# Both layer norms by block and batch, x reloaded during the last half, gates later in the first half, feed-forward products begun ahead of the router's end

### What is the reference?

```python
mod = (silu(c) @ wmod).reshape(2, 6, 1, 256)
sa, ca, ga, sb, cb, gb = mod[:, 0], ..., mod[:, 5]
ga = (2 * (ga >= 0) - 1) * maximum(abs(ga), 0.25)      # gb likewise
h = layernorm(x) * (1 + ca) + sa
x = x + ga * attn(h)     # gated delta rule, 32 value heads of 128, causal convolution of 4 taps
h = layernorm(x) * (1 + cb) + sb
x = x + gb * ffn(h)      # 8 experts of 176 features, top 2 by softmax, and a shared expert of 352
```

### Which lines change?

Layer norm, both times: the mean products wait for one block of 512 tokens, variances, roots and diagonals are done for one batch at a time, the scale is multiplied in together with the reciprocal root (8 instructions of 512 columns on VectorE), and ScalarE adds the shift and writes `hT`. In stage one, x is loaded in four blocks ahead of wmod, and the modulation products stand between the variance products and the diagonal's. Stage one no longer ends with a wait for the stores of the gates; stage two waits for them before it loads them. In the first pass of stage two alone, the steps `gates` and `decay` stand behind the convolution of q on ScalarE and VectorE. `gb` and `vT` now lie in one buffer `stash`, which takes x during the last pass; stage three finds it there. In stage three x is updated and centred by block, the hidden products of the first two feature tiles stand ahead of the wait for the router, and the loop over blocks and tiles is unrolled into one sequence of 56 steps for all engines, in which each step's down products come before the hidden products two steps later, across blocks too.

```diff
-        return [s for s in half_order(engine) if (self.bb if s[0] in STAGE_B else self.a)]
+        found = [s for s in half_order(engine) if (self.bb if s[0] in STAGE_B else self.a)]
+        if not self.bb and engine in ("act", "dve"):
+            first = [s for s in found if s[0] not in ("gates", "decay")]
+            at = first.index(("conv", "q")) + 1
+            return first[:at] + [s for s in found if s[0] in ("gates", "decay")] + first[at:]
+        return found
...
-        def ln_pe(pe, s, mean_w, src, xc_sq, diag, ps_mean, ps_var):
...
+        def ln_pe(pe, s, mean_w, src, xc_sq, diag, ps_mean, ps_var, ready, products=None):
...
+                ready(n)
...
+            for g in range(BATCH):
+                pe.wait_ge(s["sq"], (g + 1) * NBLK // BATCH)
+                for t in range(g * LN_T, (g + 1) * LN_T):
+                    for kt in range(KT):
+                        mm = nc.tensor.matmul(ps_var[:, g, t:t + 1], xc_sq[:, kt, t * P:(t + 1) * P], mean_w[:, 0:1],
+                                              start=(kt == 0), stop=(kt == KT - 1))
+                mm.then_inc(s["var"], 1)
+            if products:
+                products()
             for n in range(NBLK):
-                pe.wait_ge(s["sq"], n + 1)
-                for t in range(n * BLK // P, (n + 1) * BLK // P):
-                    for kt in range(KT):
...
-            mm.then_inc(s["var"], 1)
-            for n in range(NBLK):
-                pe.wait_ge(s["diag"], n + 1)
+                pe.wait_ge(s["diag"], n // (NBLK // BATCH) + 1)
                 nc.tensor.matmul(ps_mean[:, n, :], mean_w, diag[:, n * BLK:(n + 1) * BLK], start=True,
...
-        def ln_act(act, s, xc, xc_sq, small):
+        def ln_act(act, s, xc, xc_sq, small, shift):
...
-            act.wait_ge(s["ve"], 1)
-            nc.scalar.activation(small[:, 1], small[:, 0], ACT.Sqrt).then_inc(s["sd"], 1)
-        def ln_dve(dve, s, src, xc, diag, small, ps_mean, ps_var, shift, scale):
+            for g in range(BATCH):
+                act.wait_ge(s["ve"], g + 1)
+                at = slice(g * LN_T, (g + 1) * LN_T)
+                nc.scalar.activation(small[:, 1, at], small[:, 0, at], ACT.Sqrt).then_inc(s["sd"], 1)
             for n in range(NBLK):
-                dve.wait_ge(s["mean"], n + 1)
-                nc.vector.tensor_tensor(xc[:, :, n * BLK:(n + 1) * BLK], src[:, :, n * BLK:(n + 1) * BLK],
...
-            dve.wait_ge(s["var"], 1)
-            nc.vector.tensor_scalar(ve, ps_var[:, 0, 0:TOK // P], EPS_LN, None, ALU.add).then_inc(s["ve"], 1)
...
-            for t in range(TOK // P):
-                ins = nc.vector.tensor_scalar(diag[:, t * P:(t + 1) * P], ident, small[:, 1, t:t + 1], None, ALU.mult)
-                if t % (BLK // P) == BLK // P - 1:
-                    ins.then_inc(s["diag"], 1)
+                b = n // (NBLK // BATCH)
+                for kt in range(KT):
+                    act.wait_ge(s["xn"], KT * n + kt + 1)
+                    nc.scalar.activation(hT[:, kt, n * BLK:(n + 1) * BLK], xc[:, kt, n * BLK:(n + 1) * BLK],
+                                         ACT.Identity, bias=mod[:, shift, kt, b:b + 1]).then_inc(s["h"], 1)
...
+        def ln_centre(dve, s, n, src, xc, ps_mean):
...
+        def ln_dve(dve, s, xc, diag, small, ps_mean, ps_var, scale, between=None):
+            for g in range(BATCH):
+                at = slice(g * LN_T, (g + 1) * LN_T)
+                ve, sd = small[:, 0, at], small[:, 1, at]
+                dve.wait_ge(s["var"], g + 1)
...
+                for t in range(g * LN_T, (g + 1) * LN_T):
+                    ins = nc.vector.tensor_scalar(diag[:, t * P:(t + 1) * P], ident, small[:, 1, t:t + 1], float(DM),
+                                                  ALU.mult, ALU.mult)
+                ins.then_inc(s["diag"], 1)
+            if between:
+                between()
             for n in range(NBLK):
+                b = n // (NBLK // BATCH)
                 dve.wait_ge(s["wide"], n + 1)
-                nc.vector.scalar_tensor_tensor(xc[:, :, n * BLK:(n + 1) * BLK], xc[:, :, n * BLK:(n + 1) * BLK],
-                                               float(DM), ps_mean[:, n, :].unsqueeze(1).to_broadcast([P, KT, BLK]),
-                                               ALU.mult, ALU.mult).then_inc(s["xn"], 1)
-            dve.wait_ge(s["xn"], NBLK)
-            for kt in range(KT):
-                for b in range(BATCH):
-                    nc.vector.tensor_scalar(hT[:, kt, b * SEQ:(b + 1) * SEQ], xc[:, kt, b * SEQ:(b + 1) * SEQ],
-                                            mod[:, scale, kt, b:b + 1], mod[:, shift, kt, b:b + 1],
-                                            ALU.mult, ALU.add).then_inc(s["h"], 1)
+                for kt in range(KT):
+                    t = xc[:, kt, n * BLK:(n + 1) * BLK]
+                    nc.vector.scalar_tensor_tensor(t, t, mod[:, scale, kt, b:b + 1], ps_mean[:, n, :],
+                                                   ALU.mult, ALU.mult).then_inc(s["xn"], 1)
...
+                sp.dma_start(means, d_cst[:, 3]).then_inc(s_loadm, 16)
+                for n in range(NBLK):
+                    at = slice(n * BLK, (n + 1) * BLK)
+                    sp.dma_start(xT[:, :, at], d_x[:, :, at]).then_inc(s_loadx[n], 16)
+                sp.dma_start(ident, d_cst[:, 0]).then_inc(s_loadi, 16)
                 for dst, src in ((cT[:], d_c), (wmod[:], d_wmod)):
                     sp.dma_start(dst, src).then_inc(s_loadc, 16)
-                for dst, src in ((cst1[:], d_cst[:, 2:4]), (ident, d_cst[:, 0]), (xT[:], d_x)):
-                    sp.dma_start(dst, src).then_inc(s_loadx, 16)
-                for dst, src in ((wba[:], d_wba), (dt[:], d_dt.partition_broadcast(P)),
+                for dst, src in ((tri, d_cst[:, 2]), (wba[:], d_wba), (dt[:], d_dt.partition_broadcast(P)),
                                  (alog[:], d_alog.partition_broadcast(P)), (normw[:], d_norm)):
...
-                sp.wait_ge(s_rowsd, 48)
 
             @block.tensor
             def _(pe):
...
-                pe.wait_ge(s_ln["h"], KT * BATCH)
-                pe.wait_ge(s_load, 64)
+                def modulation():
...
+                def ready(n):
+                    if n == 0:
+                        pe.wait_ge(s_loadm, 16)
+                    pe.wait_ge(s_loadx[n], 16)
+                ln_pe(pe, s_ln, means, xT, xsq, diag, psA, psB, ready, modulation)
+                pe.wait_ge(s_load, 80)
+                pe.wait_ge(s_ln["wide"], NBLK)
                 for t in range(NT):
+                    if t % (BLK // P) == 0:
+                        pe.wait_ge(s_ln["xn"], KT * NBLK // BATCH * (t // LN_T + 1))
+                        pe.wait_ge(s_ln["h"], KT * (t * P // BLK + 1))
                     for kt in range(KT):
...
                         sp.dma_start(wo[b][:], d_wo[kh]).then_inc(ld_zo[b], 16)
                 blocks_step(Half(0, -1, bb=False))
                 sp.wait_ge(s_nl, 4)
-                sp.dma_start(gb[:].rearrange("p u t -> p (u t)"),
...
+                sp.dma_start(stash[:], d_x).then_inc(s_ldx3, 16)
 
 
...
-                pe.wait_ge(s_x1, KT * BATCH)
-                ln_pe(pe, s_ln2, means[:], x3, xsq, diag, psA, psB)
-                pe.wait_ge(s_ln2["h"], KT * BATCH)
+                ln_pe(pe, s_ln2, means, x3, xsq, diag, psA, psB, lambda n: pe.wait_ge(s_x1, KT * (n + 1)))
                 pe.wait_ge(s_ld3, 16 * 6)
                 for t in range(NT):
+                    if t % (BLK // P) == 0:
+                        pe.wait_ge(s_ln2["h"], KT * (t * P // BLK + 1))
...
+                def hidden(n):
+                    f, at = n % FT, starts[n // FT]
+                    if n >= 2:
+                        pe.wait_ge(s_g3, 2 * n - 2)
+                    else:
+                        pe.wait_ge(s_ln2["xn"], KT * NBLK)
+                    for w, ps in ((wg, pg[n % 2]), (wu, pu[n % 2])):
+                        for kt in range(KT):
+                            last = mm(ps, w[:, kt, f * P:(f + 1) * P], hT[:, kt, at:at + BLK],
+                                      start=(kt == 0), stop=(kt == KT - 1))
+                    last.then_inc(s_gu, 1)
+                def combine(n):
+                    f, at = n % FT, starts[n // FT]
+                    mm(pc[n % 2], expert16[:, f * P:(f + 1) * P], combT[:, at:at + BLK], start=True,
+                       stop=True).then_inc(s_pc, 1)
+                def down(n):
+                    f = n % FT
+                    pe.wait_ge(s_g3, 2 * n + 2)
+                    if f == 0 and n:
+                        pe.wait_ge(s_out, KT * (n // FT))
+                    for nt in range(KT):
+                        last = mm(py[nt], wd[:, f, nt * P:(nt + 1) * P], hid[n % 2][:],
+                                  start=(f == 0), stop=(f == FT - 1))
+                    last.then_inc(s_y3, 1)
+                hidden(0)
+                hidden(1)
...
-                pe.wait_ge(s_cv, 1)
```

(135 more changed lines are left out.)

109 lines of the change are left out of this document (21 added, 88 removed).

### Where does the old version spend its time?

One profiled execution on the slowest core, in us unless ns is written; L12 is line 12 of the kernel. 1 busy time (PEld: TensorE's weight loads), 2 busy tenths in 40 slices (PEclk: granted clock), 3 DMA queues, 4 the chain that ended last, 5 costly groups with the idle time before them and its releaser, 6 DMA issues. The chain is left out here.

```text
span 3607.4 us, 67592 instructions
## 1 busy us (share of the span) xinstructions
PE 2937.7 (81%) x22030; PEld 2051.7 (57%) x22030; DVE 2372.6 (66%) x5171; ACT 1900.2 (53%) x4529; POOL 1194.7 (33%) x1544
## 2 busy tenths in 40 slices
PE   5578888888887878887887878888888888768999
PEld 4356566656665656566665555665666566644343
DVE  3577777767677767676777777776767677533222
ACT  1366566656665656565665656665666566520010
POOL 0243334333333443344343334433333344300000
PEclk7699999989999999898999989998999899878999
DMA  1211111111111111111111111111111111120000
GB/s 50 66 44 44 44 42 33 43 42 44 40 41 39 44 45 44 45 44 43 33 44 44 44 44 38 36 43 42 44 40 41 39 44 38 20 88 0 6 6 12
DMA packets 461875, 142.28 MB, mean 39 GB/s; under 512 B 360089, under 2 KB 443289, under 8 KB 456628
## 3 DMA queue, kind: packets, MB, share of 16 engines
q1 hardware_dynamic: 461492, 137.43, 15.8%
HBM read 92.54 MB, written 44.83 MB: 38 GB/s over the span
## 5 line engine op out<-in xcount | busy, mean ns | idle before, releaser
L686 PE MATMUL pp<-hT,wq 128*128 128x512 f32 x1024 | 488.2, 616 | 22.9 <-DVE XI L1211 16.0
L1283 POOL TENSOR_SCALAR ff<-oss,rq 128x2 f32<-128x2 f32 x256 | 92.4, 361 | 881.2 <-ACT t L970 869.4
L1261 POOL TENSOR_TENSOR XI<-raw,XI 128x512 f16<-128x512 f32 x192 | 222.0, 1156 | 402.8 <-ACT XI L926 400.7
L783 PE MATMUL bk<-S,qk 128*128 128x256 f32 x512 | 190.1, 455 | 185.0 <-DVE S L1161 127.6
L686 PEld LDWEIGHTS pp<-hT,wq 128*128 128x128 f32 x1024 | 192.7, 198 | 238.0 <-issue 178.3
L1152 DVE SCALAR_TENSOR_TENSOR R<-bk,neg,vs 128x128 f32<-128x128 f32 x512 | 155.7, 346 | 258.0 <-PE bk L784 253.1
L794 PE MATMUL bk<-R,TT 128*128 128x128 f32 x1024 | 205.1, 333 | 103.9 <-ACT t L954 101.1
L815 PE MATMUL pp<-wz,hT 128*128 128x256 f32 x1024 | 273.7, 416 | 0.0
L794 PEld LDWEIGHTS bk<-R,TT 128*128 128x128 f32 x1024 | 170.8, 230 | 179.3 <-DVE R L1152 73.0
L954 ACT ACTIVATE t<-bk,eg 128x128 f32<-128x128 f32 x512 | 159.0, 361 | 214.7 <-DVE R L1152 214.7
L1181 DVE SCALAR_TENSOR_TENSOR on<-o,ff,zs 128x128 f32<-128x128 f32 x512 | 196.1, 429 | 113.1 <-POOL ff L1289 94.1
(11 more groups left out here) (214 smaller groups left out, 6935.5 us busy)
## 6 DMA issues: line engine op xcount, KB each, us to landing
gb<-gate_rows SPq DMA_DIRECT2D x32, 1024.0 KB, 6.1
n_rows<-gb SPq DMA_DIRECT2D x128, 256.0 KB, 2.3
wq<-in_wqkv SPq DMA_DIRECT2D x32, 512.0 KB, 3.2
wz<-in_wz SPq DMA_DIRECT2D x32, 256.0 KB, 3.2
wo<-in_wo SPq DMA_DIRECT2D x32, 256.0 KB, 4.0
block_inverses<-WH SPq DMA_DIRECT2D x64, 128.0 KB, 1.8
NB<-n_rows SPq DMA_DIRECT2D x32, 128.0 KB, 3.0
Tw<-block_inverses SPq DMA_DIRECT2D x256, 16.0 KB, 2.8
```

Of the source, the lines that this page charges most:

```text
L686: last = mm(ps[:], wq[a][:, kt, co:co + HD], hT[:, kt, at:at + BLK], start=(kt == 0), stop=(kt == KT - 1))
L783: mm(bk[:, 0:256], qk[b][:, 1, c * CH:(c + 1) * CH], S[:], start=True, stop=True)
L1261: g_.tensor_tensor(blocks(XI[l - 1], size, 0, 1, 0), XF[g].rearrange("p u (q e) -> p u q e", e=size), blocks(XI[l - 1], size, 0, 0, 0), AL ...
```

### How long did it take before?

| what | before |
|---|---|
| median of 3 runs | 3607.14 us (3599.48 to 3612.33) |
| the profiled execution's own time | 3609.0 us |
| its span in the trace | 3607.4 us |
| busy, share of the span | TensorE 81%, VectorE 66%, ScalarE 53%, GpSimd 33% |
| stage one (first instruction of stage two) | 0 to 93.9 us |
| first pass of stage two: first projection, first decay step | 100.6 us, 103.6 us |
| stage three, up to the first hidden product | 3205.9 to 3280.8 us |
| stage three, 4 blocks of 14 feature tiles | 3280.8 to 3602.7 us |
| one feature tile of it in the chain | 3.43 + 0.32 + 1.91 = 5.66 us |
| granted TensorE clock, share of full: 0 to 21, 21 to 51.6, 51.6 to 98 us | 1.00, 0.83, 0.51 |
| the same: 230 to 3100, 3206 to 3281, 3281 to 3607 us | 0.91, 0.66, 0.99 |
| all loads of stage three landed | by about 3228 us |

### What was expected?

Three places were said to count, stage one as a serial chain, with 31 full passes unchanged. Gains of 16 + 2.5 - 6 + 27 + 6.6 = 46 us gave 3561 us, range 3545 to 3581.

### Did it help?

Run time went down by 0.9%.

| | before | after |
|---|---|---|
| median of 6 runs each | 3606.92 us (3599.48 to 3615.05) | 3578.08 us (3566.24 to 3581.78) |
| span of the profiled execution | 3607.4 us | 3575.7 us |
| ratio, 95% interval | | 0.991 (0.9889 to 0.9931) |

A forecast was written before the change was run, and what follows sets the result against it.

The forecast's parts named there:

- the head of stage three: Start of stage three: no wait for x, norm by blocks, two hidden tiles under the router; first down product 27 us earlier.
- forecast 19: Stage three: norm by blocks overlaps update, centring and roots with TensorE; with no wait for x, logits start 19 us earlier.
- the 13.27, at 0.52, that the forecast kept: Stage three: the logits themselves were expected to take 13.27 us, as before.
- 6.6 us at the ends of token blocks: Stage three's loop: TensorE waits about 2.2 us at each of four block ends; three go, saving 6.6 us.
- the forecast's way to the slower side: Unrolled loop: instruction fetching adds 1 us to each of 56 steps of 5.66 us, giving 3617 us; chance of slower 0.02.
- 18.5 us in stage one: Stage one: gate products start 16 us earlier, and not waiting for the stores' landing gives 2.5 us.
- The gate products were expected at 36 us: Stage one: gate products begin after the first batch, near 36 us instead of 51.62, 16 us earlier.
- not near 5: Stage one: with x loaded ahead, the mean products can start near 5 us instead of 20.95.
- the closing wait: End of stage one: not waiting for the stores' landing gives 2.5 us.
- the first pass loses: First pass of stage two: decay step of 4.29 us now stands before the norm of k, which comes 6 us later.
- I give them no change: Stage two: the 31 full passes keep their order, so no change in their time was expected.

### Why was the prediction right and wrong?

The forecast was 3561 us, range 3545 to 3581; measured were 3578.08 us, inside, with 28.8 us gained where 46 were summed up. The range was wide enough for this; the sum was not right.

**The main cause: the head of stage three.** In the traces, the way from that stage's start to the first down product fell from 84.5 to 55.4 us. With stage three changed alone the kernel took 3581.5 us against 3609.8 us before on the same chip, the whole gain; with stages one and two changed alone it took 3608.0 us, a ratio of 0.9993 (0.998 to 1.0005). The forecast put 27 us on this stretch, and it gave 29.0, in three parts. The wait of 7.84 us for the loads of x and the mean matrix is gone and the norm runs by blocks, which together brought the logits from 43.9 to 26.5 us after the stage's start (17.4 us, forecast 19). The logits themselves took 9.88 us, at a granted clock of 0.72, instead of the 13.27, at 0.52, that the forecast kept. And with the two tiles of hidden products put back behind the router the first down product came 8.3 us later, though 3.0 us of that came back, because the clock had then risen before the loop.

**Misread: 6.6 us at the ends of token blocks.** The forecast took the 2.2 us between the last combine product and the down product behind silu and the two multiplications, as the chain of waits shows them, for idle TensorE. The chain follows one branch; TensorE did the down products of the tile before in that time. Its own timeline in the kernel before shows it:

```profile
3358.03 0.38 PE L1401 MATMUL psB<-combT,expert 27*128 x1
3358.35 1.98 PE L1409 MATMUL psB<-hid,wd 128*128 128x512 f32 x4
3360.63 1.55 PE L1409 MATMUL psB<-hid,wd 128*128 128x512 f32 x3 [0.30 <-DVE hid L1488]
```

Idle were 0.30 us at each of the four ends. Behind each of the three inner ends a pair of hidden products also took 3.63 us instead of 3.43, as the chain of the kernel before shows:

```profile
3362.61 3.43 PE psA L1399 x8
...
3366.36 3.63 PE psA L1399 x8
```

The last end lost its idle time too, since silu had waited for the combine product and now waits only for the hidden products ahead of it. In all the ends gave 2.3 us, not 6.6: with the change whole but its hidden products behind the router, where the clock had risen in time, the stretch from the first down product to the end took 314.7 us against 317.0 before. With the whole change it took 317.7, because its start at a low clock (3.78 us for down products of 1.98, 4.66 us for hidden products of 3.43) cost 3.0 us. This term was wrong outright. The loop written out in full cost nothing for fetching: its tiles take 5.66 us as before and TensorE was busy for all of 290 us in it, so the forecast's way to the slower side did not occur.

**Right in sum by luck: 18.5 us in stage one.** Measured were 18.0. The gate products were expected at 36 us and came at 44.10, 8 us late. ScalarE's first instruction waited for wmod until 15.59 us and held up the squares, for which TensorE stood idle 1.70 us; the mean products started at 6.68 us and not near 5; the variance products took 10.46 us instead of 8.86, while the granted clock fell to 0.50; and the small steps on VectorE that finish the modulation vectors (2.6 us, from 38.48 us on) still stood ahead of the multiplications. That the gate products then took 7.33 us at a granted clock of 1.00 instead of 13.45 at 0.52, which no term of the forecast had, and that the closing wait was worth 4.3 us (from their end to stage two 28.9 us before, 24.6 after) and not 2.5, made up for it. In four other traces of the same stage the gain was 13.5 to 16.5 us.

**Right: the first pass loses.** 6 us were forecast. From the start of stage two to the second weight load it lost 7.3 us in the first pair of traces and 5.9 in the second. With the steps `gates` and `decay` put back in their old place, the norm of k came 29.0 us after the start of stage two instead of 33.6, so 4.6 us are due to the order, shown by that run. Of the rest 2.25 us lie ahead of it: the first load's issue on the DMA queue of SyncE took 2.61 us where it took 0.36 before, and the loads behind it came that much later. It took 2.61 to 2.64 us in all five traces without stage one's closing wait for the gates' stores, and 0.35 to 0.36 in the three with it, so about half of what the wait was worth comes back here. That the queue was still at work on those stores is argued; no run put that wait back alone.

**Missed: the passes.** "I give them no change", said of the full passes of stage two, was the step that failed most for the size of the result: the forecast had no term for their scatter. Thirty passes of equal instructions took 9.2 us more in the first trace of after than in that of before, 2860.4 against 2851.2 us. It is not the shared buffer: with the buffer and the old stage one they took 2853.4 us. It is not the new stage one for certain either: the changed kernel unaltered, traced again in a later series on another chip, took 2849.0 us for them, where the kernel before took 2855.9, and 3564.03 us in all, 50 us under the kernel before there. It does not need another chip either: of the first six runs of the changed kernel two took 3566.2 and 3568.0 us. The difference goes with the granted clock of single passes, 93 us at 0.92 to 0.96 and 95 us at 0.89 to 0.91, and with their number in an execution. The forecast's terms sum to 46.1 us and the first pair of spans lies 31.6 us apart by the same stretches. Of the 14.5 us between, 9.2 are the passes, 7.3 the loop (6.6 forecast, 0.7 lost), 1.3 the first pass and 0.5 stage one, less 2.0 more than forecast in stage three's head and 1.8 at the end of stage two, which is scatter.

**What stays open.** Of five traces with the new stage one, four had 2856 to 2860 us in the passes and one 2849; three with the old one had 2851, 2853 and 2856. Their short passes (93.6 us or less, the first and last of the thirty left out) were 0, 1, 1, 2 and 5 with the new stage one, and 4, 4 and 5 with the old. With stages one and two changed alone no gain could be told in ten runs, although the second weight load came 6.5 us earlier. Whether the moment at which the passes start shifts the odds of short ones, or the chip does, or neither, is not settled by so few. No run held the clock fixed, and that the clock sets the length of a pass, and not the other way round, is not shown.

### What carries over to other kernels?

A chain of waits shows one branch: before a gap in it is booked as idle time, the engine's own timeline must show that it did nothing there. When work is moved ahead of a load, look for an instruction on another engine that still waits for that load in front of its queue; here one silu held up the squares by 4 us, and TensorE stood idle for 1.7 of them. In a kernel whose clock falls and rises within its passes, a gain of ten microseconds at the start can vanish in the scatter of the passes, so judge it by the stretch that it changes, in more than one trace.

### What was not expected of the hardware?

The granted clock seems not to be trusted ahead of its first change in a trace. The record gives 1.00 for the first 21 us after and the first 32 us before. In that time before, 48 modulation products took 10.37 us, the same as the 10.38 us that they took after at a recorded 0.50. The weight loads say it more sharply; all are of 128 by 128 float32. First those of the modulation and gate products before, at a recorded 1.00 and 0.52 (shortest, median and longest ns), then after, at 0.50 and 1.00:

```profile
L331 PEld LDWEIGHTS psB<-scT,wmod x48: 288/333/338, 7.7 to 17.7; 128*128 128x128 f32 x48
L341 PEld LDWEIGHTS psA<-wba,hT x64: 186/333/334, 51.6 to 64.5; 128*128 128x128 f32 x64
...
L354 PEld LDWEIGHTS psB<-scT,wmod x48: 333/333/333, 28.0 to 38.0; 128*128 128x128 f32 x48
L371 PEld LDWEIGHTS psA<-wba,hT x64: 187/192/192, 44.1 to 51.1; 128*128 128x128 f32 x64
```

A load of 333 ns goes with the low clock and one of 192 ns with the full one, but the first row has 333 ns at a recorded 1.00. So the modulation products before most likely ran at the low clock, whatever the record says.

One loop of equal instructions settled in a rhythm with the clock: in long stretches of the first trace of before, two successive passes took 191.2 us together (95.3 and 95.9), and in that of after 191.2 us as well (94.9 and 96.3), with the split shifted, at a mean clock near 0.90 in both. Within one pass the clock falls more than once: in the one from 1424.49 us of the first trace of before it was 0.50 in three separate stretches, of which the longest, with TensorE busy for 3.67 of 6 us, is

```profile
1469.49:1475.49 6.00, 3.67 (x16) 3.27 (x16) 5.66 (x18) 3.69 (x9) 4.47 (x6) 0.50 0.00 0
```

A pass left this rhythm for about 93 us and a clock of up to 0.96 without any difference in its instructions. The Trainium skill, "TensorE: Matmul & The Clock Gate", section "Part 1: The HAM clock gate (the "warmup" mystery)", describes a gate with two levels, 1.2 and 2.4 GHz; the traces agree, with single stretches at 0.50 and 1.00 of the full clock.
